# Gated cross-attention with a routed expert layer on one core: key masks placed by transfers, and the turns in another PSUM bank

### Which function is being tuned?

```python
def _L0_xattn_ref(q, k, v, Wq, bq, Wk, bk, Wv, bv, Wo, bo):
    qh = (q @ Wq + bq).reshape(B, LQ, HEADS, D_K).transpose(0, 2, 1, 3)
    kh = (k @ Wk + bk).reshape(B, LKV, HEADS, D_K).transpose(0, 2, 1, 3)
    vh = (v @ Wv + bv).reshape(B, LKV, HEADS, D_K).transpose(0, 2, 1, 3)
    scores = jnp.einsum('bhqd,bhkd->bhqk', qh, kh) * scale
    attn = jax.nn.softmax(scores, axis=-1)
    out = jnp.einsum('bhqk,bhkd->bhqd', attn, vh)
    return out.transpose(0, 2, 1, 3).reshape(B, LQ, D_MODEL) @ Wo + bo
...
x = x + jnp.tanh(g_xattn[0]) * _L0_xattn_ref(_layernorm(x, axis=-1), ctx_512, ctx_512, ...)
x = x + jnp.tanh(g_ffn[0]) * _L0_ffn_ref(_layernorm(x, axis=-1), ...)   # top 2 of 8 experts, gelu
```

### What does the change do?

- `km` holds a whole quad in each of its two halves. In place of GpSimd's product a sequence, 16 transfers a quad copy each head's eight rows of `kst` into that head's columns; the rest of `km` is cleared once at the start by VectorE. The constants for the mask are gone.
- The loads of contexts, rows and expert weights are interleaved with these transfers in the same queue; the expert weights are loaded in four parts behind the masks of quads 9, 11, 13 and 15.
- The three turns of a step go to columns 128 to 511 of the second bank of `pair_ps`. They wait for VectorE's copy of the turned weights out of that bank, and the wait for the evictions of `misc_ps` moves behind the second weighted sum, ahead of the projections. VectorE makes that copy ahead of the quad's evictions.
- Four buffers of the expert stage lie in the space of `km`.

```diff
-        km = sb("km", [128, 2, 2, CH, LK], F32R)
+        km = sb("km", [128, 2, 2, CB, CH, LK], F32R)
...
+        late_keys = km[:, :, :, :, :, :].rearrange("p u t b r k -> p (u t b r k)")
+        w1_now = late_keys[:, 0:2 * F].rearrange("p (u f) -> p u f", u=2)
...
+        turned_rows = pair_ps[:, 1, T:4 * T]
...
+            def mask_keys(c, u):
+
+                sp.wait_ge(k_done, c + 1)
+                if c < 2:
+                    sp.wait_ge(masks_made, 11 + c)
+                else:
+                    sp.wait_ge(s_done, 8 * (c - 1))
+                for h in range(HEADS):
+                    rows = slice(h * DK, (h + 1) * DK)
+                    sp.dma_start(km[rows, u, :, :, h % CH, 0:KV].bitcast(F32).rearrange("p t j k -> p (t j) k"),
+                                 kst[rows, u, :, :].bitcast(F32).rearrange("p t (j k) -> p (t j) k", k=KV)
+                                 ).then_inc(km_in[u], 16)
...
+            for c in range(QUADS):
+                if c % 2 == 0 and c // 2 + 1 < LOADS:
+                    load_x(c // 2 + 1)
+                if c + 2 < QUADS:
+                    load_ctx(c + 2, c % 2)
+                mask_keys(c, c % 2)
+                if c in (9, 11, 13, 15):
+                    load_experts((c - 9) // 2)
...
# GpSimd, one step
-                if has(k, 0):
-                    place_, j = half_of(u, 0)
...
-                    nc.gpsimd.tensor_tensor(
-                        km[:, u % 2, :, :, 0:KV],
-                        kst[:, place_, :, j * KV:(j + 1) * KV].bitcast(F32).unsqueeze(2).broadcast_to([128, 2, CH, KV]),
-                        headmask[:, :].unsqueeze(1).unsqueeze(3).broadcast_to([128, 2, CH, KV]),
-                        ALU.mult).then_inc(km_done, 1)
...
# ScalarE
-                        at(act, km_done, 4 * c - 4)
+                        at(act, km_in[buf], pair * KM_IN)
...
-                    nc.scalar.activation(tT[:, first * T:last * T], misc_ps[:, first * T:last * T],
+                    nc.scalar.activation(tT[:, first * T:last * T], turned_rows[:, first * T:last * T],
...
# VectorE
-            nc.vector.memset(km[:, :, :, :, :].bitcast(F32), 0.0).then_inc(masks_made, 1)
...
+            for half in range(2):
+                nc.vector.memset(km[:, half, :, :, :, :].bitcast(F32), 0.0).then_inc(masks_made, 1)
...
                 if has(k, 1):
                     maxima(0)
+                if has(k, 2):
+                    turned(k - 2, 1)
                 if has_quad(k):
...
-                if has(k, 2):
-                    turned(k - 2, 1)
                 if has_norm(k):
...
# TensorE
-                    pe.wait_ge(km_done, b + 1)
+                    pe.wait_ge(km_in[half], (turn if u == 0 else turn + 1) * KM_IN)
...
                 if has_turn(k):
-                    if has_quad(k):
-                        quad_read(k, u, turn)
-                    else:
-                        projections_read(k - 1)
+                    if has(k, 2):
+                        pe.wait_ge(ptB_sb, 2 * k - 2)
...
-                        last = nc.tensor.transpose(misc_ps[:, 0:T], xn[:, (u - 1) % 2, 1, :], ident[:, :])
+                        last = nc.tensor.transpose(turned_rows[:, 0:T], xn[:, (u - 1) % 2, 1, :], ident[:, :])
...
                 if has_turn(k):
+                    if has_quad(k):
+                        quad_read(k, u, turn)
+                    else:
+                        projections_read(k - 1)
                     pe.wait_ge(turn_sb, k + 1)
```

More of the change, by code:

```diff
@@ L74, in flamingo @@
         neg_ident = sb("neg_ident", [128, 128], F32R)
-        head16 = sb("head16", [128, HEADS])
-        headmask = sb("headmask", [128, CH])
         restmask = sb("restmask", [RR, HALF * DK])
@@ L168, in flamingo @@
         nrow = part(late, O_NROW, ROWS_DEEP, 2, D + 1)
[L169 to L172, removed]
+        late_keys = km[:, :, :, :, :, :].rearrange("p u t b r k -> p (u t b r k)")
+        w1_now = late_keys[:, 0:2 * F].rearrange("p (u f) -> p u f", u=2)
+        w1_low_now = late_keys[:, 2 * F:4 * F].rearrange("p (u f) -> p u f", u=2)
+        xgT = late_keys[:, 4 * F:4 * F + 2 * TILE].rearrange("p (u s) -> p u s", u=2)
+        xgT_low = late_keys[:, 4 * F + 2 * TILE:4 * F + 4 * TILE].rearrange("p (u s) -> p u s", u=2)
         s_ps = ps("s_ps", [T, 4, 512])
@@ L199, in flamingo @@
         v_rest_done = sem("v_rest_done")
-        km_done = sem("km_done")
+        km_in = [sem(f"km_in{u}") for u in range(2)]
         turn_ps = sem("turn_ps")
@@ L269, in flamingo @@
         LAST_STEP = B + 5
-        ALL_CONSTS = 15
+        ALL_CONSTS = 12
         TURNS = (B - XB) // XB - 1
+        KM_IN = 16 * HEADS
         CLEAR = TILES // 2 // TURNS
@@ L329, in load_x, with load_experts @@
                              x[n * XB:(n + 1) * XB].rearrange("b p d -> p b d")).then_inc(x_in, 16)
+            def mask_keys(c, u):
[9 more added lines that the diff above has]
+                                 ).then_inc(km_in[u], 16)
+            def load_experts(part):
+                if part < 2:
+                    place = experts[:, :, 0:F] if part == 0 else w1_low.rearrange("p (e f) -> p e f", e=E)
+                    sp.dma_start(place, W1.rearrange("e d f -> d e f")).then_inc(experts_in, 16)
+                if part == 2:
+                    for c in range(FC):
+                        sp.dma_start(experts[:, :, O_W2 + c * D:O_W2 + (c + 1) * D],
+                                     W2[:, c * 128:(c + 1) * 128, :].rearrange("e p d -> p e d")).then_inc(experts_in, 16)
+                if part == 3:
+                    with nc.allow_non_contiguous_dma("one bias per partition"):
+                        for c in range(FC):
+                            sp.dma_start(experts[:, :, O_B1 + c],
+                                         b1[:, c * 128:(c + 1) * 128].rearrange("e p -> p e")).then_inc(experts_in, 16)
+                    sp.dma_start(experts[:, :, O_B2:BUNDLE], b2.partition_broadcast(128)).then_inc(experts_in, 16)
             load_ctx(0, 0)
@@ L394, in _ @@
                                          base=0, pattern=[[-1, 128]], channel_multiplier=1))
[L395 to L399, removed]
             make(nc.gpsimd.memset(restmask[:, :], 1.0))
@@ L535, in step @@
                 if has_quad(k):
-                    c, _, phase = quad(k, u, turn)
+                    c, pair, phase = quad(k, u, turn)
                     buf = 1 - u // CB
@@ L548, in step @@
                         if isinstance(c, int) and c == 0:
-                            act.wait_ge(masks_made, 10)
+                            act.wait_ge(masks_made, 9)
                         at(act, av_done, 8 * c - 8)
@@ L633, in _ @@
             nc.vector.memset(moments[:, :, :], 1.0).then_inc(masks_made, 1)
-            nc.vector.memset(km[:, :, :, :, :].bitcast(F32), 0.0).then_inc(masks_made, 1)
             nc.vector.memset(v_pairs[:, :, :, :, :], 0.0).then_inc(masks_made, 1)
             nc.vector.memset(v_rest[:, :, :, :, :], 0.0).then_inc(masks_made, 1)
-            dve.wait_ge(masks_made, 7)
+            dve.wait_ge(masks_made, 6)
             pairs = v_pairs.rearrange("p u b j c -> p (u b j) c")
@@ L641, in _ @@
             dve.wait_ge(const_made, 5)
[L642 to L645, removed]
+            dve.wait_ge(masks_made, 7)
             nc.vector.tensor_copy(
@@ L963, in scores @@
                     v = (u - 1) % 2
+                    half, j = half_of(u, 1)
                     pe.wait_ge(q_done, b + 1)
-                    pe.wait_ge(km_done, b + 1)
+                    pe.wait_ge(km_in[half], (turn if u == 0 else turn + 1) * KM_IN)
                     at(pe, exp_done, 2 * b)
@@ L970, in scores @@
                             last = nc.tensor.matmul(s_ps[:, t, 0:CH * LK], qst[rows, v, qpart, :],
-                                                    km[rows, v, kpart].rearrange("p r k -> p (r k)"),
+                                                    km[rows, half, kpart, j].rearrange("p r k -> p (r k)"),
                                                     start=(n == 0), stop=(n == 2))
@@ L1057, in step @@
                     if has(k, 0):
-                        last = nc.tensor.transpose(misc_ps[:, 0:T], xn[:, (u - 1) % 2, 1, :], ident[:, :])
+                        last = nc.tensor.transpose(turned_rows[:, 0:T], xn[:, (u - 1) % 2, 1, :], ident[:, :])
                     if has(k, 3):
                         pe.wait_ge(cc_done, k - 2)
-                        last = nc.tensor.transpose(misc_ps[:, T:2 * T], cc[:, (u - 1) % 2, :], ident[:, :])
+                        last = nc.tensor.transpose(turned_rows[:, T:2 * T], cc[:, (u - 1) % 2, :], ident[:, :])
                     if has(k, 5):
-                        last = nc.tensor.transpose(misc_ps[:, 2 * T:3 * T], xn[:, (u - 1) % 2, 0, :], ident[:, :])
+                        last = nc.tensor.transpose(turned_rows[:, 2 * T:3 * T], xn[:, (u - 1) % 2, 0, :], ident[:, :])
```

(2 more changed lines are left out.)

### Where does the old version spend its time?

The page is one execution under the profiler, slowest core; times in us unless marked ns, Lnnn a source line. Parts: engine busy times, 40 slices in busy tenths (PEclk is TensorE's granted clock), DMA queues, the critical chain, the costliest instruction groups (busy, mean ns, idle before and its releaser), DMA issues.

```text
span 930.3 us, 21972 instructions
## 1 busy us (share of the span) xinstructions
PE 648.0 (70%) x6162; PEld 560.1 (60%) x6162; DVE 558.4 (60%) x1876; ACT 400.6 (43%) x997; POOL 501.2 (54%) x626
## 2 busy tenths in 40 slices
PE   3999999999999999994000000007999999999900
PEld 2777777777777777773000000007999999999900
DVE  4576676666676666765822222244666676766668
ACT  1566566666666666664000000004555555555500
POOL 2555555555555555562077777782555555556510
PEclk9999999999999999997555555557999999999955
DMA  3001110111111292000011111112222222222279
GB/s 93 6 24 39 40 60 8 56 37 60 37 60 37 62 271 66 2 2 2 3 54 51 52 53 51 54 43 58 76 74 79 76 78 74 77 76 79 60 240 313
DMA packets 71586, 62.44 MB, mean 67 GB/s; under 512 B 16514, under 2 KB 65156, under 8 KB 71556
## 3 DMA queue, kind: packets, MB, share of 16 engines
q1 hardware_dynamic: 43680, 30.20, 11.4%
q0 software_dynamic: 8704, 17.91, 6.0%
q10 hardware_dynamic: 19172, 13.98, 4.8%
HBM read 30.46 MB, written 31.60 MB: 67 GB/s over the span
## 4 chain that ended last, share of the span: by engine, by line
PE 60%; issue 15%; DVE 11%; POOL 8%; DMA 2%; DVEq 2%; ACT 1%; POOLq 0%; SPq 0%
PE pair_ps L1134 14%; POOL routed L477 8%; PE s_ps L982 4%; PE s_ps L1123 4%; PE s_ps L1125 4%; PE s_ps L1124 4%; PE s_ps L970 4%; PE pair_ps L992 4%; PE av_ps L1008 3%; PE misc_ps L1074 3%; PE misc_ps L1058 2%; PE misc_ps L1033 2%; PE av_ps L1005 2%; DVE xs L932 2%; PE misc_ps L1040 2%
## 5 line engine op out<-in xcount | busy, mean ns | idle before, releaser
L489 POOL DMA_INDIRECT expert_out<-late,row_now x144 | 142.2, 987 | 117.0 <-DVE late L906 94.0
L477 POOL DMA_INDIRECT routed<-late,slot_now x128 | 127.2, 994 | 68.4 <-issue 36.0
L1110 PE MATMUL misc_ps<-ident,late 128*128 128x128 f32 x144 | 28.3, 279 | 184.5 <-DMA late<-routed 183.5
L430 POOL TENSOR_TENSOR rstd<-mean_var,half_power 128x2 f32 (+1 forms) x69 | 48.3, 700 | 186.9 <-DVE mean_var L708 186.9
L614 ACT ACTIVATE late<-s_ps,late 128x256 f32<-128x256 f32 x288 | 113.0, 475 | 75.7 <-PE s_ps L1125 75.7
L1134 PE MATMUL pair_ps<-late 128*128 128x128 f32 x1152 | 140.0, 275 | 0.0
L1134 PEld LDWEIGHTS pair_ps<-late 128*128 128x128 f32 x1152 | 134.8, 192 | 0.1
L1110 PEld LDWEIGHTS misc_ps<-ident,late 128*128 128x128 f32 x144 | 18.3, 144 | 185.8 <-issue 185.8
L605 ACT ACTIVATE xgT<-misc_ps 128x256 fp32r<-128x256 f32 x72 | 27.7, 385 | 223.6 <-PE misc_ps L1110 223.6
L656 DVE TENSOR_REDUCE mx<-s_ps 128x8 fp32r<-128x616 f32 x128 | 102.2, 798 | 34.0 <-PE s_ps L970 31.4
L533 ACT ACTIVATE pt<-pair_ps 128x512 f32<-128x512 f32 x128 | 76.5, 597 | 65.1 <-PE pair_ps L992 65.0
(11 more groups left out here) (151 smaller groups left out, 1576.2 us busy)
## 6 DMA issues: line engine op xcount, KB each, us to landing
routed<-empty ACTq DMA_DIRECT2D x12, 774.0 KB, 4.6
late<-routed SPq DMA_DIRECT2D x72, 129.0 KB, 2.1
late<-expert_out SPq DMA_DIRECT2D x16, 512.0 KB, 6.0
xs<-in_x SPq DMA_DIRECT2D x8, 512.0 KB, 4.0
arena<-in_L_ffn_W SPq DMA_DIRECT2D x2, 2048.0 KB, 11.2
out_x<-xs ACTq DMA_DIRECT2D x16, 256.0 KB, 6.1
expert_out<-late,row_now POOLq DMA_INDIRECT x144
arena<-in_L_ffn_W SPq DMA_DIRECT2D x4, 512.0 KB, 6.2
```

What stands on the lines that cost most here:

```text
L477: nc.gpsimd.indirect_dma_start(out=routed, out_offset=bass.IndirectOffsetOnAxis(ap=slot_now[:, u, c:c + 1], axis=0), in_=nrow[:, u, c, :], ...
L489: nc.gpsimd.indirect_dma_start(out=expert_out, out_offset=bass.IndirectOffsetOnAxis(ap=row_now[:, u, s_:s_ + 1], axis=0), in_=yb[:, u, s_, ...
```

### What were the times without the change?

| | before |
|---|---|
| time, median of 3 (lowest to highest) | 931.82 us (931.24 to 932.76) |
| profiled execution: its time, its span | 932.02 us, 930.3 us |
| busy over the span: PE, PEld, DVE, ACT, POOL | 648.0, 560.1, 558.4, 400.6, 501.2 us |
| 20 to 430 us (attention): PE, DVE, ACT, POOL busy of 410 us | 387.35, 276.17, 250.19, 226.71 us |
| 20 to 430 us: granted clock of PE, DMA share | 1.00, 0.17 |
| 580 to 930 us (experts and sum): PE busy of 350 us, granted clock | 250.51 us, 0.86 |

### What was expected?

The prediction took TensorE to set the pace in the attention stage. From 931.8 us it took off 14 for the evictions' wait and added 0.5 for the start, giving 918 us, range 912 to 926 us.

### Did it help?

The edit saved 1.1% of the run time.

The changed kernel takes 922.36 us (920.53 to 923.43) against 932.29 us (931.24 to 933.91) for the kernel before on the same chip: ratio 0.9887, 95% interval 0.9872 to 0.9902, or 9.9 us less. The span of the profiled execution falls from 930.3 to 921.7 us.

The account below looks back on a forecast made before the run.

Parts of the forecast that it names:

- TensorE's wait for VectorE's evictions before the turns: Attention stage, before a step's first turn: 15.7 us of TensorE idle ends with evictions; 14 us counted as saved.
- VectorE's second maximum comes closer to the critical path: Attention steps: the reason given for counting 14 of the 15.7 us as saved.
- VectorE's copy of the turned weights has to come ahead of the evictions: Attention steps: turns wait only for this copy, moved ahead; 0.38 us earlier in a step with an eviction.
- GpSimd's product counted for nothing: Attention steps: the product, 1.22 us a step, goes, but GpSimd is not on the path; no saving.
- The start: Start of the kernel: two larger clears on VectorE and the first masks may cost 0.5 us.
- the 8.5 us counted from a context load: Transfer queue: a quad's 16 transfers at 0.53 us an issue take 8.5 us, against about 25 in four steps.
- Everything behind the stage follows unchanged: Behind the attention stage: the stage's end moves and all later work follows unchanged.
- The way to slower: Each quad's transfers land serially, 34 us against 25; scores wait some 9 us in 15 quads; near 1053 us; slower 0.09.

### Why was the prediction right?

The main cause of the 9.9 us is the move of the turns together with VectorE's new order. With these alone, and GpSimd's products kept, the kernel took 921.60 us against 933.28 (ratio 0.9878); with the masks by transfers alone it took 933.15 us, as long as before (1.0010). The new order without the other bank was not run; that the turns would then still wait for the evictions of the bank that they write is argued, not shown.

- **TensorE's wait for VectorE's evictions before the turns, 15.7 us, of which 14 were counted as saved: right in the mechanism, and so near in size partly by luck.** The idle time before the first turn of a step fell from 17.7 to 2.2 us over the attention stage. From the scores of the fourth sequence to those of the last it fell from 14.5 to 0.7 us, and this stretch became 14.70 us shorter in the profiled executions. With the turns alone it became 12.85 us shorter and with the masks alone 2.13, together 14.98: some 2 us of the 14.70 come from the masks, for which nothing was counted. The reason given for counting 14 and not 15.7, that VectorE's second maximum comes closer to the critical path, did not show: in that stretch TensorE idled 0.1 us before the matmuls that take the maxima.
- **VectorE's copy of the turned weights has to come ahead of the evictions: right.** With the copy left behind them, the same bank made the kernel slower, 943.66 us, and the first turn waited 22.9 us on that copy.
- **GpSimd's product counted for nothing: wrong by some 2 us.** TensorE waited for no product, and yet the steps became 2.13 us shorter when the masks were made by transfers and the turns stayed as they were. The product had put off GpSimd's addition of the bias rows until it ran beside VectorE's copy of the context pairs, which stands ahead of the maximum and of the key's eviction. With such an addition beside it this copy took 0.53 to 0.61 us, without any GpSimd instruction beside it 0.41 or 0.42 in the same kernel. Without the products its mean fell from 567 to 413 ns, and TensorE's wait on the key's eviction from 6.3 to 4.2 us. The Trainium skill (SBUF — State Buffer, section "SBUF: two separate sides") says that GpSimd and some VectorE instructions take a shared port pair in turn, each for a whole instruction. The longer copy beside GpSimd agrees with that; that this copy is one of those instructions, no run here shows by itself.
- **The start, put at 0.5 us: the step that was mis-sized.** It cost 4.70 us up to the scores of the fourth sequence. 2.91 of them lie ahead of the first scores: VectorE's two clears (2.14 us each) delay its first copy of the contexts from 10.01 to 12.40 us, and TensorE waits 1.86 us for the first quad's masks, whose 16 issues take 11.79 us and not the 8.5 us counted from a context load. With the clears on GpSimd and the first quad's masks by its product, the first scores came at 23.56 us in place of 26.97, and the kernel took 919.69 us (ratio 0.9861, 0.9845 to 0.9878, against 0.9887, 0.9872 to 0.9902). The other 1.79 us belong to TensorE's speed, for which the sum had no term: in this stretch TensorE was busy 19.23 us in place of 16.49 with nearly the same number of matmuls, and the 12 of the second sequence's scores took 1.15 us in place of 0.70. The masks alone do not bring this about: with them alone the stretch took 17.99 us (18.11 before), and with the turns alone 19.37 us.
- **Everything behind the stage follows unchanged: nearly.** From the scores of the last sequence to the end it is 1.40 us longer in the profiled execution, and 0.26 to 2.23 us longer in those of the four other kernels. What makes it differ is not settled.
- **The way to slower, transfers that land too late for the scores: it came once, and not in each quad.** The one wait for a mask transfer in the stage is the 1.9 us at the start. Later quads take 11.6 to 13.0 us for their 16 issues, not the 34 us that this way would need, and stay within the four steps that they have (24.3 us from one quad's first issue, at 54.70, to the next one's, at 78.95).

So the sum is -14.70 us in the steps, +4.70 at the start and +1.40 behind the stage: -8.6 us of the span, where the forecast had -14 and +0.5 and nothing behind the stage. The medians differ by 9.9 us; the profiled execution of the changed kernel (923.43 us) was the slowest of its four. The time of 922.36 us is 4.4 us above the forecast of 918, mainly by the start.

### What carries over to other kernels?

Where one engine waits for the same accumulator bank in step after step, look for free columns in a bank whose reader finishes earlier, and move that reader ahead in its engine's order in the same change: here the bank without the order cost 10 us, and with it saved 11.7. Work taken off an engine that nobody waits for may still be worth nothing, since what replaces it has a start of its own: 256 transfers took GpSimd's 78.0 us away and left the time where it was. Price the first use of a new path separately from its steady state.

### What did the runs show of the hardware?

- A transfer inside the core of 19.2 KB in 64 pieces of 308 bytes took 0.74 us of its queue's issue time (11.79 us for the first 16), where the loads of contexts (77 KB) and rows (512 KB) from memory took 0.29 to 0.53 us in the kernel before.
- VectorE's copy of 65x512 fp32 elements took 0.41 or 0.42 us with no GpSimd instruction beside it, and 0.53 to 0.61 us beside GpSimd's addition of 128x128 elements, in the kernel before.
- TensorE's speed at the start is seen in durations alone: the granted clock reads 1.00 from 20 us on, while 12 score matmuls take 1.15 us at first and 0.70 later. In the kernel before and with the masks alone the second scores (30.96 and 33.76 us) already have the short duration. In the four kernels with the turns in the other bank, the second scores (30.70 to 34.09 us) have the long one, whether the first scores came late or not, and whether or not the masks were transfers. Before the rise, TensorE's work differs between the two sets in the place of the turns and in the gaps around them; what sets the moment of the rise is open. The Trainium skill (TensorE: Matmul & The Clock Gate, section "What's actually happening") says that the low clock is the default and that activity releases it; the long durations at the start agree.
